# A three-layer CIN tower over 39 embedding fields: replicated rows copied tile by tile, gathers two chunks ahead, and another order of chunk 0's and chunk 1's copies

**Trace summary.** How to read it: one execution, slowest core, us unless ns; L and a number is a source line. 1 busy time by engine, 2 the same in 40 slices (tenths; PEclk the granted TensorE clock), 3 DMA queues, 4 the chain that set the end, 5 groups by cost and what they waited for, 6 DMA issues and landing times.

```text
span 1202.0 us, 18241 instructions
## 1 busy us (share of the span) xinstructions
PE 1165.1 (97%) x4070; PEld 748.6 (62%) x4070; DVE 1135.9 (94%) x1049; ACT 844.2 (70%) x1026; POOL 995.6 (83%) x643
## 2 busy tenths in 40 slices
PE   0899999999999999999999999999999999999999
PEld 0456666666666666666666666666666666666664
DVE  3699999999999999999999999999999999999962
ACT  2477767777776777777677777767687776768754
POOL 7888888888888888888888888888888888876650
PEclk9999999999999999999999999999999999999999
DMA  6887455566556556645556764565566555565100
GB/s 190 175 185 182 117 132 130 124 155 155 124 119 137 123 127 155 155 121 116 141 121 131 156 151 116 118 143 119 137 153 149 118 115 143 122 141 150 49 1 1
DMA packets 127055, 156.23 MB, mean 130 GB/s; under 512 B 84849, under 2 KB 90609, under 8 KB 123666
## 3 DMA queue, kind: packets, MB, share of 16 engines
q1 hardware_dynamic: 113794, 152.84, 53.0%
q0 software_dynamic: 10240, 2.64, 2.4%
q10 hardware_dynamic: 2960, 0.18, 0.2%
HBM read 151.69 MB, written 3.87 MB: 129 GB/s over the span
## 4 chain that ended last, share of the span: by engine, by line
PE 94%; DMA 2%; POOL 1%; issue 1%; ACT 1%; DVE 0%; SPq 0%; ACTq 0%; DVEq 0%; POOLq 0%
PE ps_layer L737 87%; PE ps_layer L766 3%; PE ps_layer L764 3%; POOL emb L423 1%; PE self_ps L784 1%; DMA x_rows<-emb 1%; DMA x_shift<-x_rows 1%; PE h_straight L784 1%; PE h_turned L784 1%; PE ps_layer L784 1%; POOL z_lo L446 0%; ACT h_turned L519 0%; DVE z_nat L639 0%; SPq L326 0%; DMA emb<-table,rows_all 0%
## 5 line engine op out<-in xcount | busy, mean ns | idle before, releaser
L446 POOL TENSOR_TENSOR z_lo<-z_pool,z_hi 128x1024 fp32r<-128x1024 f32 x288 | 685.3, 2398 | 72.9 <-ACT z_hi L501 69.7
L737 PE MATMUL ps_layer<-z_hi,w_hi 128*128 128x512 f32 x958 | 469.4, 490 | 0.0
L737 PE MATMUL ps_layer<-z_nat,w_all 128*128 128x512 f32 x906 | 430.2, 598 | 31.4 <-DVE z_nat L639 31.4
L737 PE MATMUL ps_layer<-z_hi,w_lo 128*128 128x512 f32 x958 | 379.3, 396 | 0.0
L423 POOL DMA_INDIRECT emb<-table,rows_now x290 | 276.0, 952 | 90.1 <-issue 55.8
L501 ACT ACTIVATE z_hi<-z_pool 128x1024 fp32r<-128x1024 f32 x288 | 303.7, 1054 | 52.7 <-DVE z_pool L639 40.5
L501 ACT ACTIVATE z_hi<-z_ps 128x1024 fp32r<-128x1024 f32 x191 | 196.1, 1027 | 205.6 <-DVE z_ps L639 200.3
L737 PE MATMUL ps_layer<-z_lo,w_hi 128*128 128x512 f32 x958 | 302.8, 397 | 3.3 <-POOL z_lo L446 2.3
L737 PEld LDWEIGHTS ps_layer<-z_nat,w_all 128*128 128x128 f32 x906 | 172.8, 191 | 164.7 <-issue 140.5
L639 DVE TENSOR_TENSOR z_nat<-x_quad,h_straight 128x1024 f32<-128x1024 f32 x192 | 233.1, 1214 | 14.4 <-ACT h_straight L512 12.2
L737 PEld LDWEIGHTS ps_layer<-z_hi,w_hi 128*128 128x128 f32 x958 | 181.0, 189 | 87.8 <-issue 52.8
(11 more groups left out here) (89 smaller groups left out, 431.1 us busy)
## 6 DMA issues: line engine op xcount, KB each, us to landing
x_quad<-x_rows SPq DMA_DIRECT2D x384, 128.0 KB, 2.7
x_shift<-x_rows SPq DMA_DIRECT2D x288, 156.0 KB
x_quad<-x_rows SPq DMA_DIRECT2D x96, 256.0 KB
x_self<-x_rows SPq DMA_DIRECT2D x96, 78.0 KB
x_quad<-x_rows SPq DMA_DIRECT2D x32, 192.0 KB
emb<-table,rows_now POOLq DMA_INDIRECT x290
x_rows<-emb SPq DMA_DIRECT2D x153, 20.0 KB
w_all<-w SPq DMA_DIRECT2D x2, 1280.0 KB, 9.6
```

Of the source, the lines that this page charges most:

```text
L446: nc.gpsimd.tensor_tensor(part(z_lo, job, c, q), z_of(job, c, q), part(z_hi, job, c, q).bitcast(F32), ALU.subtract).then_inc(lo_made[PSPLI ...
L737: return nc.tensor.matmul(ps[bank][:], w[0:rows, at + t, :], v[0:rows, t, :], start=opens and first and j is jobs[0] and t == 0, stop=clos ...
```

**Old kernel.**

- time, median of 3: 1203.86 us (1203.72 to 1204.99)
- profiled execution: its own time, its span: 1203.77 us, 1202.0 us
- TensorE matmuls busy: 1165.1 us (97%)
- VectorE busy: 1135.9 us (94%)
- GpSimd busy: 995.6 us (83%)
- ScalarE busy: 844.2 us (70%)
- SyncE's hardware DMA queue: 113794 packets, 152.84 MB, 53.0% of 16 engines
- copies into `x_quad`: 384 of 128 KB, 96 of 256 KB, 32 of 192 KB
- chain that ended last, by engine: PE 94%, DMA 2%, POOL 1%, issue 1%, ACT 1%

**Reference program.**

```python
def _cin(x, Ws, bs):                     # x: 1024 x 39 x 16, three layers of 128 maps
    F0 = x.shape[1]
    h = x
    outs = []
    n = len(Ws)
    for i, (W, b) in enumerate(zip(Ws, bs)):
        L = W.shape[-1]
        Fk = h.shape[1]
        Wr = W.reshape(F0, Fk, L)
        z = jnp.einsum('bfd,bgd->bfgd', x, h)
        cur = jax.nn.relu(jnp.einsum('bfgd,fgl->bld', z, Wr) + b[None, :, None])
        if i != n - 1:
            h = cur[:, :L // 2]
            direct = cur[:, L // 2:]
        else:
            direct = cur
        outs.append(direct)
    return jnp.concatenate(outs, axis=1).sum(-1)

e = jnp.stack([tbl_0[ids[:, 0]], ..., tbl_38[ids[:, 38]]], axis=1)
z = _cin(e, [W0, W1, W2], [b0, b1, b2])
h = jnp.concatenate([z, dense_ctx], axis=1)
h = jnp.maximum(h @ W_top1 + b_top1, 0.0)
h = jnp.maximum(h @ W_top2 + b_top2, 0.0)
y = h @ W_top3
```

**Modification.**

- `x_quad`: each tile of 128 partitions x 512 columns is now filled by one DMA of 16 groups of eight partitions (the tenth tile by two). A group holds one field, and a field's 64 hidden maps are spread over other partitions and tiles than before, so `by_quads` permutes the weights to match. Before, a DMA filled 32 partitions with two neighbouring fields for two tiles (three in the last).
- The loop gathers chunk c+2 instead of c+3, and the start gathers two chunks instead of three. SyncE stores chunk c+2 after the products of layer 0 instead of ahead of them.
- Chunk 1's stores stand on ScalarE ahead of the activations that read layer 0 of chunk 0, not behind them.
- Chunk 0's copies into `x_self` and `x_shift` are issued half by SyncE and half by ScalarE. ScalarE's rounding of layer 2's weights moves behind them, and VectorE's low parts of layer 2's weights behind the first products.

```diff
--- before.py
+++ after.py
@@ -60,11 +60,20 @@
 FIRST = "0N2 2N2 4N2 6N1"
 FIRST_CHUNKS = 1
 SHIFT_ENDS = (2, 4, 6, T0)
+LOW_COPIES, HIGH_COPIES = (0, 1), (2, 3)
 QUAD_ENDS = (2, 4, 6, TX)
+G = 8
+GROUPS = P // G
 SELF_LOADS = SPT + 1
 SHIFT_LOADS = (SPT + 1, SPT, SPT, 2)
-QUAD_LOADS = (QUADS, QUADS, QUADS, QUADS + 1)
-QUAD_FIELDS = [list(range(0, 10)), list(range(10, 19)) + [9], list(range(19, 29)), list(range(29, 39))]
+QUAD_LOADS = (2, 2, 2, TX - 6 + 1)
+LAST_QUADS = (0, 0, 1, 2)
+
+
+def quad_field(t, p):
+
+    block = QUADS * t + (p // R if t < TX - 1 else LAST_QUADS[p // R])
+    return (R // G * block + p % R // G) % F
 
 
 def layer_jobs(layer, jobs=None):
@@ -286,11 +295,29 @@
                 eng.dma_start(dst, emb[slot][fl * BC:(fl + 1) * BC, 0:n * D].rearrange(
                     "b (m d) -> b m d", d=D)).then_inc(x_stored, 16)
 
-        def load_self(eng, c):
-            for j in range(SPT):
-                rows = slice(j * F, (j + 1) * F)
-                eng.dma_start(x_self[rows], x_rows(0, [[1, F], [1, 1]], c)).then_inc(x_self_in, 16)
-            eng.dma_start(x_self[SPT * F:P], x_rows(SELF0, [[1, SPARE], [1, 1]], c)).then_inc(x_self_in, 16)
+        def load_self(eng, c, copies=range(SPT + 1)):
+            for j in copies:
+                if j < SPT:
+                    rows = slice(j * F, (j + 1) * F)
+                    eng.dma_start(x_self[rows], x_rows(0, [[1, F], [1, 1]], c)).then_inc(x_self_in, 16)
+                else:
+                    eng.dma_start(x_self[SPT * F:P], x_rows(SELF0, [[1, SPARE], [1, 1]], c)).then_inc(x_self_in, 16)
+
+        def load_shift(eng, c, g, copies=range(SPT + 1)):
+            t, end = spans(SHIFT_ENDS)[g]
+            if end == T0:
+                left = x_shift[:, T0 - 1, :]
+                eng.dma_start(left[0:F], x_rows(FAR, [[1, F], [1, 1]], c)).then_inc(x_shift_in[g], 16)
+                eng.dma_start(left[F:LEFT], x_rows(NEAR, [[1, LEFT - F], [1, 1]], c)).then_inc(x_shift_in[g], 16)
+                return
+            for j in copies:
+                if j < SPT:
+                    rows = slice(j * F, (j + 1) * F)
+                    eng.dma_start(x_shift[rows, t:end].rearrange("p t n -> p (t n)"),
+                                  x_rows(j * T0 + t, [[1, F], [1, end - t]], c)).then_inc(x_shift_in[g], 16)
+                elif t == 0:
+                    eng.dma_start(x_shift[SPT * F:P, 0:2, :],
+                                  x_rows(SELF0 - NEAR, [[1, SPARE], [2 * NEAR, 2], [1, 1]], c)).then_inc(x_shift_in[g], 16)
 
         block = ctx.enter_context(nc.Block())
 
@@ -314,31 +341,15 @@
                 store_rows(sp, c, q % QS, 0, F, range(FL))
                 store_rows(sp, c, q % QS, F, XROWS, range(WRAPS))
 
...
             def load_quad(c, q, g):
-                t, end = spans(QUAD_ENDS)[g]
-                for k in range(QUADS):
-                    rows, fields = slice(k * R, (k + 1) * R), QUAD_FIELDS[k][t:end]
-                    n = len(fields) if fields[-1] > fields[0] else len(fields) - 1
-                    sp.dma_start(x_quad[q % 2][rows, t:t + n].rearrange("p t n -> p (t n)"),
-                                 x_rows(fields[0], [[0, R], [1, n]], c)).then_inc(x_quad_in[q % 2][g], 16)
-                    if n < len(fields):
-                        sp.dma_start(x_quad[q % 2][rows, end - 1], x_rows(fields[-1], [[0, R], [1, 1]], c)
-                                     ).then_inc(x_quad_in[q % 2][g], 16)
+                for t in range(*spans(QUAD_ENDS)[g]):
+                    to = x_quad[q % 2][:, t, :]
+                    if t < TX - 1:
+                        parts = [(to, GROUPS, quad_field(t, 0))]
+                    else:
+                        parts = [(to[R:P], GROUPS - R // G, quad_field(t, R)), (to[0:R], R // G, quad_field(t, 0))]
+                    for rows, n, field in parts:
+                        sp.dma_start(rows, x_rows(field, [[1, n], [0, G], [1, 1]], c)).then_inc(x_quad_in[q % 2][g], 16)
 
             def load_top():
 
@@ -357,10 +368,10 @@
             store_rows(sp, 0, 0, 0, F, (0, 1))
             store_rows(sp, 0, 0, F, XROWS, (0,))
             sp.wait_ge(x_stored, X_STORE)
-            load_self(sp, 0)
+            load_self(sp, 0, LOW_COPIES)
             sp.wait_ge(shift_cleared, 1)
             for g in shift_parts:
-                load_shift(0, g)
+                load_shift(sp, 0, g, LOW_COPIES)
             for g in quad_parts:
                 load_quad(0, 0, g)
             for j in first_jobs:
@@ -368,7 +379,7 @@
             sp.wait_ge(x_stored, X_STORE * 2)
             load_self(sp, 1)
             for g in shift_parts:
-                load_shift(1, g)
+                load_shift(sp, 1, g)
             sp.wait_ge(w0_made, 1)
             for g in quad_parts:
                 load_quad(1, 1, g)
@@ -380,16 +391,15 @@
                         load_top()
                         break
                     two_on = not (last and q == QS - 2)
+                    for j in jobs0:
+                        wait_made(sp, j, c)
                     if two_on:
                         emb_there(i, q + 2)
                         store_x(c + 2, q + 2)
-                    for j in jobs0:
-                        wait_made(sp, j, c)
-                    if two_on:
                         wait_apart(sp, x_stored, X_STORE * (c + 3))
                         load_self(sp, c + 2)
                         for g in shift_parts:
-                            load_shift(c + 2, g)
+                            load_shift(sp, c + 2, g)
                     for j in jobs2:
                         wait_made(sp, j, c)
                     if two_on:
@@ -413,11 +423,11 @@
 
             def gather_rows(i, c, q):
 
-                wait_apart(pool, x_stored, X_STORE * (c - 2))
+                wait_apart(pool, x_stored, X_STORE * (c - 1))
                 wait_apart(pool, emb_in[(q - 2) % QS], 16 * GATHERS * (i + (q - 2) // QS + 1))
                 nc.gpsimd.tensor_copy(rows_now[q % 2][:], rows_all[:, bass.ds(c, 1), :].rearrange(
                     "p o m -> p (o m)")).then_inc(rows_copied, 1)
-                wait_apart(pool, rows_copied, c - 2)
+                wait_apart(pool, rows_copied, c - 1)
 
             def gather_piece(rows, slot, m):
                 nc.gpsimd.indirect_dma_start(
@@ -432,7 +442,7 @@
             pool.wait_ge(first_ids_in, 16)
             add_bases(ids_first[:, 1:], 0, FIRST_CHUNKS)
             pool.wait_ge(rows_made, 1)
-            for c in range(3):
+            for c in range(2):
                 for m in range(GATHERS):
                     gather_piece(rows_all[:, c, m:m + 1], c, m)
                 if c == FIRST_CHUNKS - 1:
@@ -452,20 +462,20 @@
             def body(i, last):
                 for q in range(QS):
                     c = i * QS + q
-                    more = not (last and q + 3 >= QS)
+                    more = not (last and q + 2 >= QS)
                     if more:
-                        gather_rows(i, c + 3, q + 3)
-                        gather(q + 3, 0, 1)
+                        gather_rows(i, c + 2, q + 2)
+                        gather(q + 2, 0, 1)
                     split_lo(lo1[0], c, q)
                     split_lo(lo1[1], c, q)
                     if more:
-                        gather(q + 3, 1, 2)
+                        gather(q + 2, 1, 2)
                     split_lo(lo1[2], c, q)
                     if more:
-                        gather(q + 3, 2, 5)
+                        gather(q + 2, 2, 5)
                     split_lo(lo1[3], c, q)
                     if more:
-                        gather(q + 3, 5, GATHERS)
+                        gather(q + 2, 5, GATHERS)
                     for j in lo2:
                         split_lo(j, c, q)
 
@@ -489,8 +499,11 @@
             act.wait_ge(emb_in[0], 16 * GATHERS)
             store_rows(nc.scalar, 0, 0, 0, F, (2, 3))
             store_rows(nc.scalar, 0, 0, F, XROWS, (1,))
-            act.wait_ge(w_in[1], 16)
-            round_w(2)
+            act.wait_ge(x_stored, X_STORE)
+            load_self(nc.scalar, 0, HIGH_COPIES)
+            act.wait_ge(shift_cleared, 1)
+            for g in range(len(SHIFT_ENDS) - 1):
+                load_shift(nc.scalar, 0, g, HIGH_COPIES)
             act.wait_ge(small_in, 48)
 
             def split_hi(job, c, q):
@@ -545,11 +558,13 @@
             half2 = jobs2[len(jobs2) // 2 - 1]
             assert not half2.turned and all(j.turned for j in jobs2[len(jobs2) // 2:])
             copy_self(0)
-            relu_h(0, first_jobs[-1], None)
-            relu_h_turned(0)
+            act.wait_ge(w_in[1], 16)
+            round_w(2)
             act.wait_ge(emb_in[1], 16 * GATHERS)
             store_rows(nc.scalar, 1, 1, 0, F, range(FL))
             store_rows(nc.scalar, 1, 1, F, XROWS, range(WRAPS))
+            relu_h(0, first_jobs[-1], None)
+            relu_h_turned(0)
             for j in early:
```

(31 more changed lines are left out.)

**Forecast.** It took TensorE to set the time in the loop and expected gains only in the start: 1.1 + 0.5 + 1.9 = 3.5 us off 1203.86, so 1200.4 us, range 1198.4 to 1202.8.

**Effect.** The kernel needs nearly the same time, 0.19% less.

The changed kernel takes 1201.92 us (median of 20, 1201.26 to 1203.16) against 1204.34 us (median of 20, 1202.65 to 1205.66) for the kernel before: a ratio of 0.9981, 95% interval 0.9975 to 0.9987, so 2.3 us less by the ratio (2.4 us between the medians). Its profiled execution took 1201.72 us, its span is 1199.9 us against 1202.0.

The account below looks back on a forecast made before the run.

Parts of the forecast that it names:

- the loop gives nothing: Loop, 400 to 435 us: TensorE is busy all 35.00 us and sets the time, so nothing is expected there.
- the wait for chunk 1's shifted rows: Start: VectorE's 1.66 us wait at 59.79 us goes, with TensorE's 2.0 us lack between 60 and 70 us; 1.9 us.
- storing chunk 1 earlier brings this gain: Start: chunk 1 stored about 8 us earlier, so its shift copies are there when VectorE wants them; 1.9 us.
- 0.5 us by a sooner low part: Start: chunk 1's stores no longer delay ScalarE's first high part; the low part TensorE awaits 1.01 us comes 0.5 us earlier.
- 1.1 us by issuing chunk 0's copies from two engines: Start: last copy of chunk 0's first shift group goes out 1.1 us earlier; product and matmuls move by as much.
- the strongest way to the other side: Start: one-row replicated copies load the DMA engines, shift and replicated rows land later: 1205.5 us; slower given 0.09.
- the terms of 1.1 and 0.5 us: Start: chunk 0's copies issued from two queues, 1.1 us; the sooner low part for TensorE, 0.5 us.
- the largest term: Start: 1.9 us from VectorE's wait for chunk 1's shift copies going, as chunk 1 is stored about 8 us earlier.

**Why the prediction was right in the time and wrong in the cause.**

**The main cause.** The gain is the new form of the copies into the replicated tiles: put alone into the kernel before they gave 1201.78 us, ratio 0.9982, and the whole change gave 1201.92 us, ratio 0.9981; with the old copies put back the changed kernel took 1204.57 us, ratio 1.0002. They matter in one place, the start. From 28 us on the DMA engines are full with chunk 0's copies, and what chunk 1 needs stands behind them. The new copies alone move 248 GB/s there instead of 208, and the whole change 267. So the backlog ends earlier: from the issue of chunk 1's last store to the first copy of chunk 1 it is 3.23 us with the new copies alone, instead of 5.97. In the whole change the copies of chunk 1 go out at 42.66 instead of 47.99 us, and the waits of VectorE for chunk 1's shifted rows (0.36 and 1.66 us, before the operations at 56.90 and 59.79 us) are gone. From the first activation that reads chunk 0's layer 0 to the second pair of side-by-side matmuls (64x512, layer 0 beside layer 2) it is 61.44 instead of 63.77 us. TensorE does not make these 2.3 us up otherwise, as it is busy all the time in the loop behind.

**The other parts cancel, as far as the medians go.** With the new copies, the two issuing engines and the later gathers, but chunk 1's stores left late, the kernel took 1200.58 us (0.9957 to 0.9981), 1.2 us less than with the new copies alone (0.9973 to 0.9991); moving the stores forward on ScalarE gave 1.3 us of it back. The intervals overlap, and neither the two issuing engines nor the later gathers were tried alone.

**Right: the loop gives nothing.** TensorE is busy 35.00 of 35 us between 400 and 435 us in both kernels, so a better rate of the copies can only leave the DMA engines idle for longer there.

**Right: what goes is the wait for chunk 1's shifted rows.** The prediction gave 1.9 us for it; it measured 2.3 us.

**Wrong: that storing chunk 1 earlier brings this gain.** The prediction moved the stores about 8 us forward, which is their place in ScalarE's row. From 38.51 us, where the first went out before, that would be 30.5 us. They went out at 35.36 us in the changed kernel, and at 37.06 us when they alone were moved in the kernel before, since they wait for chunk 1's gathers. These land late: chunk 0's first store went out 2.4 us after its last gather was issued (15.19 and 17.58 us), with chunk 1 it took 6.9 us (28.48 and 35.36 us), in the stretch where the DMA engines are full. With the early stores alone SyncE's copies went out 1.15 us earlier (46.84 us), which would not cover waits of 2.0 us; the waits went because VectorE also asked 2.38 us later, and the time was 1204.87 us, ratio 1.0006. With the stores put back behind the activations the changed kernel took 1200.58 us, ratio 0.9969. The missed step is what a move in an in-order queue does to what stands behind it. While ScalarE stands and issues, the activations that restart TensorE stand too: first activation at 38.44 us instead of 37.84, and at 40.22 us with the early stores alone. With the stores issued by SyncE in the changed kernel the first activation came at 37.16 us and the time was 1199.75 us, ratio 0.9963.

**Wrong: 0.5 us by a sooner low part.** With chunk 1's stores out of the way, ScalarE was to make its first high part, and GpSimd the low part behind it, 0.5 us sooner. The high part did come 0.2 us sooner (42.39 for 42.60 us), and TensorE's first matmuls on the low part 0.17 us sooner (46.11 for 46.28 us). But VectorE's products had started 0.60 us later, behind the late activations, and at the next low part of GpSimd TensorE waits 0.76 us and starts at 52.99 instead of 52.38 us. The term came to nothing.

**Mis-sized: 1.1 us by issuing chunk 0's copies from two engines.** From the first copy of chunk 0 to the first product it is 5.95 us instead of 6.66 us. That is 0.7 us. Over all kernels that were run it scatters: 5.61 to 7.34 us, 6.27 on average, in the seven that issue from two engines, and 6.66 to 7.15 us, 6.88 on average, in the four that issue from one. From chunk 0's first store to its first product the averages are 9.88 and 10.24 us, so some 0.4 us of the 1.1 are borne out. In the trace of the changed kernel the first store also went out 0.47 us later (17.58 for 17.11 us), so that the first matmul came only 0.12 us earlier. The Trainium skill (DMA: Bandwidth & Descriptors, Issuing engines are not separate DMA queues) says that issuing from several engines saves only time on the sequencer. The trace agrees: the last copy of the first group went out at 22.41 us, 1.37 us after the first copy, instead of 2.81 us after it, and about half of that arrived at the product.

**Wrong sign: the strongest way to the other side.** It had the copies in pieces of one row load the DMA engines more. There are 17% more packets, and the queue's share fell from 53.0 to 49.0%. The prediction set these copies at nothing in its sum, because the DMA engines are idle almost half the time in the loop. In the start they are full, and there the copies decide; which way, no row of the kernel before could tell.

The sum was 1.1 + 0.5 + 1.9 = 3.5 us, the measured gain 2.3 us. In the two traces the first activation and TensorE's restart behind it came 0.60 us later, a loss where the terms of 1.1 and 0.5 us stood, and the wait gave 2.33 us; that is 1.73 us at the second pair of side-by-side matmuls (101.61 to 99.88 us). Another 0.3 us lies between the second pair and the last (1020.21 and 1019.89 us), within what the runs scatter there (1019.86 to 1020.24 us), and the spans differ by 2.1 us. That the time fell into the range is luck in part: the largest term was credited to the early stores, which alone gained nothing (1204.87 us), and was paid by copies that the sum put at nothing.

**What to carry to other kernels.**

A DMA that is on no critical path in the loop can set the time in the start, where all transfers of two chunks stand in one backlog: look for windows with the DMA share at 1, and ask what is behind it. Before moving an issue forward in an in-order engine, read when its own wait ends, and what work then stands behind that wait; give it to an engine with nothing urgent. Find one stretch of the program that has the same length in all kernels but for the wait in question (here the 61.45 us from chunk 0's first activation to the second pair of side-by-side matmuls), and small gains can be taken apart that scatter of the start and the medians would hide. When a wait has gone, ask whether the data came earlier or the engine asked later.

**What the runs showed of the hardware.**

- Copies of the same bytes in more and smaller packets were cheaper: with the new copies alone 133762 packets took 50.4% of the engines, against 113794 at 53.0%, and with the whole change 133499 took 49.0%. The share repeats: 49.1 and 49.2% in the two changed kernels that only moved chunk 1's stores. One DMA over 128 partitions in 2 KB pieces was best; two tiles a DMA in 4 KB pieces gave 51.8%, and four DMAs of 32 partitions in 4 to 8 KB pieces 55.0% in the otherwise changed kernel.
- Which rows of the scratch are read made no difference clear of noise: with 32 distinct rows instead of one the kernel before stayed at 53.6% and 1204.28 us, and with one row for a tile the changed kernel was at 50.0%, 268 GB/s and 1202.73 us (0.9980 to 0.9998, against 0.9975 to 0.9987).
- The shape of the source pattern decided much more here: with four groups of 32 instead of 16 of eight in the same 256 KB the copies came at 132 instead of 267 GB/s, SyncE's issues took 24.34 instead of 8.13 us, and the kernel 1363.3 us.
